# Sums of attention pairs laid out by transfers inside SBUF, with their reciprocals taken four pairs at a time

**Trace summary.** One profiled execution on the slowest core, in us unless ns is written; L12 is line 12 of the kernel. 1 busy time (PEld: TensorE's weight loads), 2 busy tenths in 40 slices (PEclk: granted clock), 3 DMA queues, 4 the chain that ended last, 5 costly groups with the idle time before them and its releaser, 6 DMA issues.

```text
span 2241.0 us, 51088 instructions
## 1 busy us (share of the span) xinstructions
PE 2155.6 (96%) x16290; PEld 1351.6 (60%) x16291; DVE 1374.6 (61%) x3905; ACT 1101.6 (49%) x1680; POOL 368.2 (16%) x629
## 2 busy tenths in 40 slices
PE   8999999999999999999999999999999999799998
PEld 5555565556455555555555655555555555599997
DVE  2588348844785568645883588358844785354454
ACT  1267525761477237722774267525761477233332
POOL 1011111111111111111112011111111111122222
PEclk9999999999999999999999999999999999899999
DMA  7440035102610162005400450025102610755553
GB/s 239 155 170 25 1 108 204 48 2 86 225 49 1 53 232 76 1 11 193 152 6 12 143 182 25 1 105 207 49 2 86 207 67 2 245 186 178 177 183 110
DMA packets 115651, 235.75 MB, mean 105 GB/s; under 512 B 19486, under 2 KB 42543, under 8 KB 113232
## 3 DMA queue, kind: packets, MB, share of 16 engines
q1 hardware_dynamic: 111968, 224.21, 29.6%
q0 software_dynamic: 3440, 8.43, 1.0%
HBM read 154.04 MB, written 73.17 MB: 101 GB/s over the span
## 4 chain that ended last, share of the span: by engine, by line
PE 80%; DVE 9%; issue 6%; ACT 2%; DMA 1%; SPq 1%; DVEq 0%; POOLq 0%; POOL 0%; ACTq 0%
PE ps L856 14%; PE ps L790 8%; PE ph L1716 6%; PE py L1730 6%; PE ps L876 6%; PE ps L1007 5%; PE ps L886 5%; PE ps L824 4%; PE ps L910 3%; PE ps L826 3%; DVE craw L1432 3%; PE ps L787 3%; PE ps L1051 3%; PE ps L867 2%; PE ps L820 2%
## 5 line engine op out<-in xcount | busy, mean ns | idle before, releaser
L1222 ACT ACTIVATE es<-ps 128x1024 f32<-128x1024 f32 (+1 forms) x704 | 665.0, 984 | 241.6 <-PE ps L826 178.7
L1432 DVE TENSOR_REDUCE craw<-ps 128x1 f32<-128x512 f32 x1024 | 636.4, 684 | 95.2 <-PE ps L790 93.4
L790 PE MATMUL ps<-hk,hq 64*128 64x512 f32 x1024 | 382.5, 449 | 12.9 <-DVE craw L1428 5.6
L824 PE MATMUL ps<-hq,hk 64*128 64x512 f32 x1024 | 322.8, 436 | 2.2 <-ACT es L1222 2.2
L826 PE MATMUL ps<-mrow,minus 64*128 64x512 f32 x1024 | 285.5, 390 | 0.0
L1428 DVE CUSTOM_DVE_ANT_0 ps<-ps,causal 128x512 f32<-128x512 f32 (+3 forms) x512 | 235.9, 519 | 74.6 <-PE ps L787 74.2
L790 PEld LDWEIGHTS ps<-hk,hq 64*128 64x128 f32 x1024 | 173.8, 184 | 176.1 <-DVE craw L1432 119.1
L856 PE MATMUL ps<-es,vca 128*17 128x256 f32 x4096 | 276.7, 382 | 1.1
L680 POOL TENSOR_SCALAR_AFFINE_SELECT es<-es 128x256 f32<-128x256 f32 x256 | 99.0, 406 | 619.5 <-ACT es L1222 619.5
L1754 ACT ACTIVATE hT<-ph,b1s 128x128 f32<-128x128 f32 x312 | 89.0, 368 | 184.1 <-PE ph L1716 184.1
L826 PEld LDWEIGHTS ps<-mrow,minus 64*128 64x128 f32 x1024 | 165.4, 185 | 11.0
(11 more groups left out here) (211 smaller groups left out, 2845.3 us busy)
## 6 DMA issues: line engine op xcount, KB each, us to landing
w1s<-in_w1T SPq DMA_DIRECT2D x39, 1024.0 KB, 5.4
hk<-scr_kc SPq DMA_DIRECT2D x64, 512.0 KB, 5.2
scr_kc<-staged SPq DMA_DIRECT2D x16, 1024.0 KB, 4.3
scr_qc<-staged SPq DMA_DIRECT2D x32, 512.0 KB, 4.5
scr_q<-staged SPq DMA_DIRECT2D x32, 512.0 KB, 5.3
hq<-scr_qc SPq DMA_DIRECT2D x56, 256.0 KB, 4.3
hq<-scr_q SPq DMA_DIRECT2D x56, 256.0 KB, 4.1
hk<-scr_k SPq DMA_DIRECT2D x56, 256.0 KB, 4.8
```

What stands on the lines that cost most here:

```text
L790: last = mm(pb, hq[i][at, T + t * P:T + (t + 1) * P], hk[i][at, T + half * BANK:T + (half + 1) * BANK], start=True, stop=True)
L824: mm(pb[a], hk[i][rows[a], T + j * P:T + (j + 1) * P], hq[i][rows[a], T:2 * T], start=True, stop=False)
L1222: nc.scalar.activation(es[:, k % ERING, :].rearrange("p (a c) -> p a c", a=HB)[:, :, 0:w], eslot[k % 2][:].rearrange("p (a c) -> p a c", a ...
L1432: last = v.reduce_max(craw[p % 2][:, t, a:a + 1, 1 + half], pb, AX.X)
```

**Starting point.**

| | before |
|---|---|
| device time, median of 3 | 2241.0 us (2240.88 to 2242.08) |
| profiled execution: its time, its span | 2242.75 us, 2241.0 us |
| PE busy | 2155.6 us (96%) |
| DVE busy | 1374.6 us (61%) |
| ACT busy | 1101.6 us (49%) |
| POOL busy | 368.2 us (16%) |
| chain that ended last | PE 80%, DVE 9%, issue 6%, ACT 2% |
| of it at L867, the turns of a pair's sums | 2% |

**Reference program.**

```python
# B=8, T=512, C=256, H=16, D=16; context 8 x 1024 x 128
def _L0_xattn_ref(x, cross_input, ...):
    q = _heads(x @ Wq + bq); k = _heads(x @ Wk + bk); v = _heads(x @ Wv + bv)
    att = jnp.einsum('bhqd,bhkd->bhqk', q, k) * scale
    att = jnp.where(causal[None, None], att, -jnp.inf)
    y = jnp.einsum('bhqk,bhkd->bhqd', jax.nn.softmax(att, axis=-1), v)
    qc = _heads(x @ Wcq + bcq)
    kc = _heads(cross_input @ Wck + bck); vc = _heads(cross_input @ Wcv + bcv)
    attc = jnp.einsum('bhqd,bhkd->bhqk', qc, kc) * scale
    y = y + jnp.einsum('bhqk,bhkd->bhqd', jax.nn.softmax(attc, axis=-1), vc)
    y = y.transpose(0, 2, 1, 3).reshape(x.shape[0], T, C)
    return y @ Wp + bp

x = _layernorm(x + _L0_attn_ref(...))     # linear attention, 16 heads of 64
x = _layernorm(x + _L0_xattn_ref(...))
x = _layernorm(x + _L0_ffn_ref(...))      # top-1 of 8 experts, 256 -> 1024 -> 256
```

**Modification.** The sums of a pair are no longer turned. Once ScalarE has copied them to SBUF, the sync engine issues eight transfers inside SBUF: for each head and each half of the queries, one moves the 16 rows of sums to their place in the layout that the projection reads (head and value along the partitions), and one repeats the row of denominators on 16 partitions. Four pairs make up 128 partitions of 1024 columns. When the first four pairs are there, VectorE takes the reciprocals of all 128x1024 denominators in the middle of the fifth pair, and GpSimd multiplies and adds. When the last four are there, VectorE does all three steps, and the result is what the projection reads; job `yT` and its copy are gone. Both halves of `qf3` now come ahead of the projection.

```diff
-    ("qf2", "A", 2, ()), ("yT", "A", 3, ()), ("proj0", "D", 0, ()), ("proj1", "D", 0, ()), ("qf3", "A", 1, ()),
+    ("qf2", "A", 2, ()), ("qf3", "A", 1, ()), ("proj0", "D", 0, ()), ("proj1", "D", 0, ()),
...
-        if turns:
-            order.append(turns.pop())
...
-                turns.append(("turn", m // NU, 0))
...
-DVE_ORDER = reciprocals_later()
-RING = [e for e in ORDER if e[0] in ("max", "row", "turn")]
+HALF_DONE = (PAIRS // 2, NSELF + 4)
+RING = [e for e in ORDER if e[0] in ("max", "row")]
...
-        yT_s = g_s[:, :, 0:T]
+        yT_s = psum01.rearrange("p (k t) -> p k t", k=KC)
+        y_own, y_cross = [big_b[:, 2 * LR:3 * LR].rearrange("p (f w c t) -> p w f c t", f=2, w=2, c=2)[:, w] for w in range(2)]
+        y_parts = yT_s.rearrange("p k (c f t) -> p k f c t", c=2, f=2)
+        sums, dens = big_b[:, 2 * LR:3 * LR], big_b[:, 3 * LR:4 * LR]
...
+            def move_sums(b, p):
+
+                sp.wait_ge(s_keep, cur(b, PAIRS, p + 1))
+                sp.sem_inc(s_pace, 1)
...
+                for f in range(2):
+                    for a in range(HB):
+                        row, at = (f * HB + a) * ZW, (p % (PAIRS // 2)) * HB * XD + a * XD
+                        for to, frm in ((sums, zk[row:row + XD]), (dens, zk[row + XD:row + VW])):
+                            frm = frm.rearrange("p w t -> p (w t)")
+                            if to is dens:
+                                frm = frm.unsqueeze(1).broadcast_to([1, XD, T])
+                            sp.dma_start(to[at:at + XD, f * T:(f + 1) * T], frm).then_inc(s_zm, 16)
...
                     load_self(p)
+                    if p >= SLOTS:
+                        move_sums(b, p - SLOTS)
+                for p in range(PAIRS - SLOTS, PAIRS):
+                    move_sums(b, p)
...
-                    nc.gpsimd.tensor_tensor(yn[:], zt[:, :, 0:XD], rec[:].unsqueeze(2).broadcast_to([P, 2 * NT * HB, XD]),
-                                            ALU.mult).then_inc(s_yn, 1)
...
+                    nc.gpsimd.tensor_tensor(sums, sums, dens, ALU.mult).then_inc(s_yn, 1)
...
+                    nc.gpsimd.tensor_tensor(y_parts[:, 0], y_own, y_cross, ALU.add).then_inc(s_ys, 1)
...
-            def turn_results(b, p):
-
-                pb = ring_slot(b, ("turn", p, 0))
-                pe.wait_ge(s_keep, cur(b, PAIRS, p + 1))
-                for w in range(2):
-                    for c in range(2):
-                        col = (w * 2 + c) * P
-                        last = tr(pb[:, col:col + P], zk[:, w, c * P:(c + 1) * P], ident[:])
-                last.then_inc(s_ring, 1)
...
-                pe.wait_ge(s_ys, cur(b, PAIRS, PAIRS))
-                job(b, "yT", turn(y_s))
+                pe.wait_ge(s_red, cur(b, NRED, NRED))
                 part(b, "qf3", 0, qfeat(3))
-                job(b, "proj0", rows(yT_s, wp_s, (0, 1)), act="yT")
+                pe.wait_ge(s_keep, cur(b, PAIRS, PAIRS))
+                part(b, "qf3", 1, qfeat(3))
+                pe.wait_ge(s_ys, (b + 1) * 2)
+                job(b, "proj0", rows(yT_s, wp_s, (0, 1)))
                 job(b, "proj1", rows(yT_s, wp_s, (2, 3)))
-                part(b, "qf3", 1, qfeat(3))
...
                     act.wait_ge(s_av, cur(b, NEXP, (p + 1) * NU))
-                    if p:
-                        act.wait_ge(s_ring, cur(b, NRING, RING_AT["turn", p - 1, 0] + 1))
+                    act.wait_ge(s_zm, cur(b, PAIRS * Z_DMA, p * Z_DMA))
                     nc.scalar.activation(zk[:].rearrange("p w t -> p (w t)"), zbank, ACT.Copy).then_inc(s_keep, 1)
...
-                for kind, p, n in DVE_ORDER:
+                for kind, p, n in ORDER:
                     if kind == "max":
                         reduce(p, n)
-                    elif kind == "turn" and p == PAIRS - 1:
-                        last_results()
-                    elif kind == "turn":
-                        reciprocals(p)
+                    elif kind == "exp" and (p, n) == HALF_DONE:
+                        dve.wait_ge(s_zm, cur(b, PAIRS * Z_DMA, PAIRS // 2 * Z_DMA))
+                        v.reciprocal(dens, dens).then_inc(s_rec, 1)
+                dve.wait_ge(s_zm, cur(b, PAIRS * Z_DMA, PAIRS * Z_DMA))
+                step(v.reciprocal(dens, dens))
+                step(v.tensor_tensor(sums, sums, dens, ALU.mult))
+                v.tensor_tensor(y_parts[:, 1], y_own, y_cross, ALU.add).then_inc(s_ys, 1)
```

More of the change, by code:

```diff
@@ L143, in heads_order @@
     order += take(MAXES + AHEAD - sum(count for _, _, count in FIRST_PARTS))
-    turns, late = [], []
+    late = []
     steps = PAIRS * NU
@@ L168, in heads_order @@
     assert not maxima
-    return order + [("part", "qf2", 0)] + turns + [("part", "qf2", 1)]
+    return order + [("part", "qf2", 0), ("part", "qf2", 1)]
 ORDER = heads_order()
[L176 to L183, removed]
-DVE_ORDER = reciprocals_later()
-RING = [e for e in ORDER if e[0] in ("max", "row", "turn")]
+HALF_DONE = (PAIRS // 2, NSELF + 4)
+RING = [e for e in ORDER if e[0] in ("max", "row")]
 RING_AT = {e: n for n, e in enumerate(RING)}
@@ L202 @@
 PLACE, SAME = places()
-NRING, NRED = len(RING), sum(e[0] == "max" for e in RING) + 1
-LAST_TURN = ("turn", PAIRS - 1, 0)
-RED_AT = {e: sum(f[0] == "max" or f == LAST_TURN for f in RING[:n + 1]) for n, e in enumerate(RING)}
+NRING, NRED = len(RING), sum(e[0] == "max" for e in RING)
+RED_AT = {e: sum(f[0] == "max" for f in RING[:n + 1]) for n, e in enumerate(RING)}
 NEXP = PAIRS * NU
@@ L270, in attentions @@
         mpad = sb("mpad", [P, P])
-        zt = sb("zt", [P, 2 * NT * HB, VW])
-        sb("spare", [P, (NT - 1) * P - 2 * NT * HB * VW])
+        sb("spare", [P, (NT - 1) * P])
         wq_s = sb("wq_s", [P, KC, C])
@@ L345, in attentions @@
         zk = sb("zk", [P, 2, T // 2])
-        rec = sb("rec", [P, 2 * NT * HB])
-        yn = sb("yn", [P, 2 * NT * HB, XD])
         y_s = sb("y_s", [P, NT, C])
@@ L426, in attentions @@
         s_keep = sem("s_keep")
-        s_zt = sem("s_zt")
+        s_zm = sem("s_zm")
         s_rec = sem("s_rec")
@@ L435, in attentions @@
         s_eid = sem("s_eid")
-        def sums_of():
-            return yn[:].rearrange("p (w t a) d -> p w t (a d)", w=2, t=NT)
         def cur(b, per, k):
@@ L448, in attentions @@
         SEL_DMA = 4 * NQ
+        Z_DMA = 2 * 2 * HB * 16
         xs_flat = xs.rearrange("t r c -> (t r c)").rearrange("(p n) -> p n", p=P)
@@ L460, in _ @@
                 sp.sem_inc(s_st[n], ST[n])
+            sp.sem_inc(s_zm, PAIRS * Z_DMA)
             wqk_v = wqkT.rearrange("(j p) c -> p j c", p=P)
@@ L580, in load_self @@
                 load_keys("k", p, 0, s_self[p % SLOTS])
+            def move_sums(b, p):
+                sp.wait_ge(s_keep, cur(b, PAIRS, p + 1))
+                sp.sem_inc(s_pace, 1)
+                if p == 0:
+                    sp.wait_ge(s_near, (b + 1) * NEAR)
+                    sp.sem_inc(s_pace, 1)
+                if p == PAIRS // 2:
+                    sp.wait_ge(s_ys, b * 2 + 1)
+                    sp.sem_inc(s_pace, 1)
+                for f in range(2):
[6 more added lines that the diff above has]
+                            sp.dma_start(to[at:at + XD, f * T:(f + 1) * T], frm).then_inc(s_zm, 16)
             with sp.Fori(0, nb) as b:
@@ L616, in _ @@
                     load_self(p)
+                    if p >= SLOTS:
+                        move_sums(b, p - SLOTS)
+                for p in range(PAIRS - SLOTS, PAIRS):
+                    move_sums(b, p)
             sp.wait_ge(s_av, NEXP * (nb + 1))
-            sp.wait_ge(s_ys, PAIRS * (nb + 1))
             for e in range(E):
@@ L682, in cut, with first_results @@
                     last.then_inc(s_cut, 1)
-                def results(p):
-                    pool.wait_ge(s_rec, b * (PAIRS - 1) + (p + 1))
+                def first_results():
+                    pool.wait_ge(s_rec, b + 1)
                     pool.sem_inc(s_past, 1)
-                    nc.gpsimd.tensor_tensor(yn[:], zt[:, :, 0:XD], rec[:].unsqueeze(2).broadcast_to([P, 2 * NT * HB, XD]),
-                                            ALU.mult).then_inc(s_yn, 1)
-                    pool.wait_ge(s_yn, b * (PAIRS - 1) + (p + 1))
+                    nc.gpsimd.tensor_tensor(sums, sums, dens, ALU.mult).then_inc(s_yn, 1)
+                    pool.wait_ge(s_yn, b + 1)
                     pool.sem_inc(s_past, 1)
-                    rows = sums_of()
-                    nc.gpsimd.tensor_tensor(y_s[:, :, p * HB * XD:(p + 1) * HB * XD], rows[:, 0], rows[:, 1],
-                                            ALU.add).then_inc(s_ys, 1)
+                    nc.gpsimd.tensor_tensor(y_parts[:, 0], y_own, y_cross, ALU.add).then_inc(s_ys, 1)
                 for kind, p, n in ORDER:
@@ L698, in _ @@
                         cut(p, n)
-                    elif kind == "turn" and p < PAIRS - 1:
-                        results(p)
+                    elif kind == "exp" and (p, n) == HALF_DONE:
+                        first_results()
```

(12 more changed lines are left out.)

**After the run.** Slower: a run takes 4.8% more time than it did.

| | before | after |
|---|---|---|
| device time, median of 4 runs | 2240.94 us (2240.09 to 2242.08) | 2349.03 us (2347.5 to 2349.62) |
| ratio to before | | 1.0481 (95% interval 1.0463 to 1.0499) |
| profiled span, mean granted clock of TensorE | 2241.0 us, 0.995 | 2345.8 us, 0.966 |

The account below looks back on a forecast made before the run. The prediction took TensorE, busy 96% of the span, to bound the kernel. Per batch element 8.5 + 3.5 - 5 = +7 us, times eight +56 us, gave 2295 us, range 2258 to 2325 us.

Parts of the forecast that it names:

- The turns give back 5 us per batch element.: Seven of a batch element's eight turns lie among score matmuls, where TensorE always has work; removing them returns about 5 us.
- The first reciprocal is covered for about 3 us by three banks of maxima and costs 3.5 us.: Mid-maxima, 1024 columns hold VectorE 6.6 us; three banks cover perhaps 3 us, and TensorE loses about 3.5 us.
- The projection starts 8 to 11 us later, at 267 to 270 us.: Batch element's end: transfers, reciprocal, product and sum delay the projection from 258.9 us; TensorE idles 8 to 11 us.
- the credit of 1 to 1.5 us for the second half of `qf3`: Batch element's end: half of qf3 done ahead of the projection cuts 8 to 11 us idle to 6.5 to 10 lost.
- The strongest way to the other side: Issues of 0.2 us, hidden middle reciprocal, about 1 us back per turn: near 2225 us; faster by over 0.2% had 6%.

**Why the prediction was wrong: right in direction, too small in the two places where TensorE stands still.**

The prediction was 2295 us, at most 2325 us; the kernel took 2349.03 us against 2240.94 us. It put the loss of a batch element at 7 us; the trace has 13.2 us. (Eight times 7 us on 2241 us is 2297 us, so its 2295 us stands 2 us under its own sum, which changes nothing here.)

**The main cause.** The change takes the reciprocals of denominators that it has first repeated on 16 partitions, 128x1024 at once, twice in each batch element, on VectorE, 6.55 us each. With both cut to 16 columns and all transfers kept, the kernel took 2238.87 us: the whole loss. The first stands in the fifth of eight pairs of heads, in the middle of the row maxima, on which TensorE depends. With it moved to where VectorE has no maxima left to take, the kernel took 2294.52 us, so its place costs about 54 us. The second stands between the last sums and the projection, with nothing left for TensorE to fill with; the difference of those two runs, 56 us, is what it costs. The kernel before took reciprocals of 16 columns (0.25 us each), seven of a batch element's eight off the path that sets the end.

The timeline of the changed kernel, with VectorE's reciprocal and its product over the same columns, shows what is special about the operation (start us, length us, engine, line, instruction):

```profile
261.42 6.55 DVE L1421 RECIPROCAL big_b<-big_b 128x1024 f32<-128x1024 f32 x1 [25.97 <-DMA big_b<-zk]
268.00 1.22 DVE L1422 TENSOR_TENSOR big_b<-big_b 128x1024 f32<-128x1024 f32 x1
```

That is 1.2 ns a column for the product and 6.4 ns for the reciprocal, 5.4 times as much. The Trainium skill, in "VectorE: DVE Perf Modes" under "Walkthrough: the 8-slice pipeline in each mode", says that the reciprocal is an iterated division with a repeat count of 8. By that, the trace agrees in kind.

Step by step:

- *"The turns give back 5 us per batch element."* Right. Six of the pairs behind the first are 0.6 to 0.9 us shorter each, 4.6 us together, and the fifth, once the reciprocal was moved out of it, is 0.9 us shorter too (16.8 against 17.7 us): 5.5 us.
- *"The first reciprocal is covered for about 3 us by three banks of maxima and costs 3.5 us."* The banks are the three of PSUM in which TensorE leaves scores for VectorE to take row maxima from. This step failed; the cost was 7.6 us. TensorE filled the free banks in 1.4 us (the reciprocal began at 196.87 us, TensorE's last matmul ended at 198.2 us) and idled 5.8 us, until VectorE was through with the reciprocal and with one more maximum. Two things were missed. First, two maxima come with each of a pair's eleven units of scores, so three banks last for only one unit and a half of 1.35 us (14.85 us for eleven), and one of the three was still unread: only two more blocks of scores went out, at 197.27 and 197.84 us. Second, TensorE's clock fell to half in the gap, so its next four microseconds of work took about 1.8 us more (7.6 less 5.8). Slack of VectorE does not help much either: it is busy for 88% of the time before that pair, and the same reciprocal in eight pieces of 0.95 us still took the kernel to 2326.84 us. The window (length, busy PE, PEld, DVE, ACT, POOL with counts, then the clock, the DMA share and GB/s):

```profile
170.00:190.00 20.00, 19.80 (x216) 12.05 (x213) 17.61 (x41) 15.67 (x21) 2.72 (x7) 1.00 0.31 81
```

- *"The projection starts 8 to 11 us later, at 267 to 270 us."* It started at 270.0 us. That it stands at the upper edge comes from elsewhere: the last pair's copy began 1.3 us later than before (253.61 against 252.31 us). Counted from that copy the forecast is 14.7 to 17.7 us, and it was 16.4 us, 10.0 us more than before. From the first issue to the last landing it was 7.1 us (forecast 5.5 to 8.7): the eighth transfer was issued 4.35 us after the first and landed 2.7 us later. The reciprocal took 6.55 us (6.6), product and sum 1.9 us (1.9). What failed is the credit of 1 to 1.5 us for the second half of `qf3` (matmuls of the next batch element's linear attention, 1.7 us of them), which is done ahead and no longer stands behind the projection. The stretch behind the start of the projection did not become shorter but 1.1 us longer (37.1 against 36.0 us): the 1.7 us are gone from it, but the projection itself took 1.6 us more, most of it at half clock, and with less work to fill, TensorE then waited 0.9 us for the layer norm; 0.3 us stay unplaced. Even with the clock kept up, by ten products that nobody reads, the stretch took 35.5 us, only 0.4 us less than before. So the end of a batch element lost 11.1 us (10.0 up to the projection and 1.1 behind it), not 8.5 us.
- *TensorE's clock* was in no term of the sum. With ten products that nobody reads placed in the idle time at the end, the clock stayed at its full level (1.00), the projection took 3.7 us, and the kernel took 2335.46 us: 13.6 us are the clock's there. In the middle some 1.8 us for each batch element, 14 us in all, are worked out from the trace and were not measured by a run of their own. The trace with the first reciprocal in eight pieces has a figure near it: the sixth pair took 18.6 us in the batch elements where the clock fell and 16.5 us where it stayed up, 2.1 us apart. The Trainium skill, "TensorE: Matmul & The Clock Gate", section "Part 1: The HAM clock gate", says that the clock has two levels and follows how busy TensorE has been; the traces agree, with granted clocks of 1.00 and 0.50.
- *The strongest way to the other side*, that VectorE's slack hides the first reciprocal, issues take 0.2 us and a turn gives back 1 us, did not come about: VectorE was 88% busy, and an issue took 0.6 us. Only the turns came near it, with 0.8 us each.

In sum, of the 13.2 us: +7.6 and +11.1 for the two places, -5.5 for the turns. The forecast had +3.5, +8.5 and -5.

**What to carry to other kernels.**

A reciprocal on VectorE costs by the column, several times what a product costs, so divide while the denominators are few on the free axis, before they are repeated for a product; repeating them first made sixteen times as many columns here. An engine that shares a small ring of buffers with the bottleneck must not be held longer than the ring lasts in time. If the engine is nearly full, cutting the hold in pieces saves only a part (22 of 54 us here); a place where it has nothing to do saved all of it. When a change leaves TensorE idle for some microseconds, count the slower matmuls behind the gap as well: here they added 1.6 to 1.8 us to gaps of 9.5 and 5.8 us.

**What the runs showed of the hardware that was not expected.**

- Work in an idle stretch can pay by itself: 20 matmuls without a use (8.75 us) ahead of the projection made the kernel 13.6 us faster (2335.46 against 2349.03 us).
- How much a fallen clock costs depends on where it comes back, not only on how long the gap was. Behind 9.5 us of idle time the same 16 matmuls took 5.21 us in one kernel and 5.90 us in another, and behind 7.3 us, with the last transfers issued from two queues, they took 6.70 us in one batch element and 5.16 us in the next. The windows of that last kernel, first batch element (last three figures: clock, DMA share, GB/s) show why: the clock fell at about 265 us, and was at half until some 275 us.

```profile
264.00:266.00 2.00, 0.00 (x0) 0.00 (x0) 2.00 (x1) 0.00 (x0) 0.00 (x0) 0.78 0.00 0
...
272.00:274.00 2.00, 2.00 (x6) 1.61 (x5) 0.84 (x2) 0.00 (x0) 0.00 (x0) 0.50 0.00 0
274.00:276.00 2.00, 2.00 (x7) 1.62 (x7) 0.60 (x2) 0.00 (x0) 0.00 (x0) 0.66 0.00 0
```

  So issuing the last transfers from two queues brought the projection forward by 2.2 us in each batch element and yet won 9.3 us in all, about half of eight times that.
- Small waits of TensorE can let the clock fall as well: with the reciprocal in pieces TensorE was busy for 8.0 of 10 us, and the clock of the next 10 us was 0.66. It fell so in five of the eight batch elements and not in the other three of the same execution.
- The sync engine took about 0.6 us to issue each 32 KB transfer inside SBUF, so eight of them kept its queue for 4.9 us. The last was issued 4.35 us after the first and landed 2.7 us later. The Trainium skill, "DMA: Bandwidth & Descriptors", section "Issuing engines are not separate DMA queues", says that several issuing engines only save the time of the issue, usually small beside the transfer. Here the first half agrees (2.2 us saved with two queues). The second holds for one transfer (0.6 us of issue, 2.7 us to its landing), but for eight small ones in a row the issue was the larger part, 4.35 of 7.1 us.
